# Second linear layer of a BitLinear feed-forward block in seven integer products per pair of row tiles

## The chip, the cores and the metric

One Trainium2 chip, eight cores. Each core computes one of the eight sequences of the batch by itself; nothing is exchanged between cores. The time is that of the slowest core in device microseconds (us). 2% either way counts as no change.

## The reference

One post-norm transformer layer over 8 sequences of 4096 rows of 1024 values in fp32. Attention without projections but for one matrix R, then a feed-forward block of two BitLinear layers (1024 to 4096 to 1024) with ternary weights and 8-bit activations. The setup also draws `R` as a normal 1024 x 1024 matrix divided by 1024, the weights as normal values times 0.02, and zero biases.

```python
def _L0_attn_ref(encoding, R):
    encR = jnp.einsum('bnd,de->bne', encoding, R)
    scores = jnp.einsum('bnd,bmd->bnm', encR, encoding)
    mask = jnp.where(jnp.tril(...), 0.0, -INF)
    A = jax.nn.softmax(scores + mask, axis=2)
    return jnp.einsum('bnm,bmd->bnd', A, encoding)

def bitlinear(x, W, b):
    w_scale = jnp.clip(jnp.mean(jnp.abs(W)), EPS, None)
    Wq = clip(round(W / w_scale), -1, 1) * w_scale
    x_scale = jnp.clip(jnp.max(jnp.abs(x), axis=-1, keepdims=True), EPS, None)
    xq = clip(round(x * (QB / x_scale)), -QB - 1, QB) * (x_scale / QB)
    return jnp.einsum('bnd,hd->bnh', xq, Wq) + b

x = _layernorm(x + _L0_attn_ref(x, R))
h = gelu(bitlinear(x, W1, b1))
x = _layernorm(x + bitlinear(h, W2, b2))
```

Two things follow from it. A scale of a weight matrix is the mean over the whole matrix, so every chunk of it has to be read once for the sum and again (or kept) for the rounding. And the two integer factors of a second linear, 8-bit hidden values and weights of -1, 0, 1, are exact, so sums and differences of them are exact too in a type with enough bits.

## The kernel before, in words

A row tile is 128 rows; there are NT = 32 of them in groups of four, taken in the order `ORDER` (groups 0, 1, 2, 4, 5, 6, 7, 3). Partitions are rows in most places. `big` and `med` are the two large regions of SBUF, `bank` the PSUM banks that rotate, `pav` the pair of banks in which an attention product or a second linear is summed, `junk` a place for results that nobody reads, `stats` the small columns.

**Attention.** POOL issues loads of the encodings with a cast to bf16 (four tiles, then the eight 128-row blocks of R, also cast, then the other 28 tiles). TensorE transposes encodings (`enc_transp`, copied out by VectorE in `enc_out`, L790), forms R times the encodings of a group (`enc_R_first`, L1066, for the first group; `enc_R` later, L1078), scores (L1094), transposes of the exponentials (L1056, copied out by ScalarE at L659), and the product with the encodings (`av`, L1119). ScalarE does the exponentials (L694) and scales each attention row into one of two staging buffers `ost` (`rows_out`, L703); POOL stores it to the DRAM tensor `y1pre_h` (L594), in its program behind all its loads of encodings. The scores of tile o come ahead of the product of tile o - 1.

**Weights, during attention.** Both matrices are 32 chunks of 128 x 1024 fp32. SP loads them into four slots (`wslot`), ScalarE sums absolute values (L644), VectorE rounds to -1, 0, 1 with two comparisons (L768, L770) into three small fp8 buffers `w8`, and SP stores these to DRAM (`w1q_h`, `w2q_h`). A slot is free for the next load when VectorE has read it. `W_PHASES` says in which positions of the order the steps fall: sums of W1 in 5 to 13, rounding of W1 mixed with sums of W2 in 14 to 22, rounding of W2 in 23 to 27; within a phase the steps are spread by the work of a tile (`w_due`).

**Change-over.** When the last group's R product is done, POOL loads the biases b1 and b2, the first stored rows and the encodings of those rows again (the residual). VectorE splits each bias in two bf16 parts (`bias_split`, L863 its first copy), adds the residual (`ysum`, L847), and prepares x of the first two tiles. SP reloads the rounded weights into SBUF. TensorE starts the first half of the first linear of tile 0 ahead of the attention product of the last tile.

**Feed-forward, one tile at a time.** For tile i TensorE runs half of `mm1(i)` (four bias matmuls L1175, then 32 matmuls of 512 columns, L1183), half of `mm2(i - 1)` (32 matmuls, L1202), and the other halves in the same manner; a pair of matmuls over four rows adds b2 at L1206. Between the eighths of `mm1(i)` it transposes the hidden values of tile i - 1 (L1151, with scale columns at L1153) and x of tile i + 1. ScalarE does the gelu of each 512 columns (L740), the copies of the transposes out of PSUM (L672) and the squares (L654, L752). VectorE takes the maximum of each 512 columns (`red`, L905), scales and rounds hidden values to int8 (`quant_h`, L913; small ones L919 to L923), adds the second linear onto the residual (`epi_a`, L943), forms the second norm (`epi_b`, `final` L964) and x of the tile after (`ysum`, `variance`, `xprep_a`, `xprep_b`). POOL computes the powers of -1/2 (L620), stores the output rows, and loads the rows and residual of the tile four ahead. There are NY = 6 row buffers `y1t`.

## Time and profile before

| | |
|---|---|
| median of 3 runs | 1707.26 us (1706.11 to 1845.78) |
| span of the profiled execution (slowest core) | 1702.1 us |
| spans of its eight cores | 1693.2 to 1702.1 us |
| granted TensorE clock, mean | 0.975 |
| busy: TensorE matmul, VectorE, ScalarE, POOL | 94%, 50%, 39%, 8% |
| HBM read, written | 126.68 MB, 41.94 MB |

The profile shows one core's execution. The span runs from its first to its last instruction. Busy shares are averages over two parts with different limits: attention with the weight steps, up to some 714 us, and the feed-forward part after it, where a tile takes about 30 us. Row labels name a source line of the kernel and the operation; numbers in brackets say how long an engine stood idle before the row, and what released it.

### The profile page before, as it was taken

The page shows a single profiled execution, that of the slowest core. Times are in us where ns is not written, and L with a number is a line of the kernel's source. Part 1 is how long each engine was busy: PE and PEld are TensorE (multiplying, and loading weights), DVE is VectorE, ACT ScalarE, POOL GpSimd, SP SyncE. Part 2 cuts the span into 40 slices and gives each one's busy share as a digit, 9 for nine tenths or more (in the row PEclk, how much of TensorE's full clock was granted, in tenths as well). Part 3 has the DMA queues.
Part 4 walks back from the last instruction along what each step waited for, and adds up shares of the span by engine and source line. Part 5 has one row for each costly group of instructions (what it writes and reads, how often), then busy time and mean ns, then how long its engine had stood idle before and what let it go on. Part 6 is the DMA issues. An engine that isn't in the chain of part 4 may idle for free.

```text
span 1702.1 us, 25447 instructions; the slowest of 8 cores (1693.2 to 1702.1 us)
## 1 busy us (share of the span) xinstructions
PE 1595.6 (94%) x8340; PEld 761.0 (45%) x8340; DVE 848.9 (50%) x1874; ACT 665.4 (39%) x1142; POOL 138.2 (8%) x238
## 2 busy tenths in 40 slices
PE   6599889999999996889999999999999999999995
PEld 3255444444445443334444444444444444444442
DVE  2233244554664632255655555565555556555542
ACT  1156543535423323334434343343434334343431
POOL 3100000000000000100100101010010101101000
PEclk9899989999999997899999999999999999999998
DMA  9955335665544418121111211111111111211000
GB/s 149 186 162 173 125 120 163 209 196 160 166 137 137 149 41 290 57 80 38 50 63 38 75 38 62 51 45 68 38 75 38 53 59 38 75 38 50 13 25 25
DMA packets 53778, 159.80 MB, mean 94 GB/s; under 512 B 6352, under 2 KB 14544, under 8 KB 53648
## 3 DMA queue, kind: packets, MB, share of 16 engines
q1 hardware_dynamic: 29232, 79.77, 15.2%
q0 software_dynamic: 24416, 78.39, 14.6%
q8 instruction: 70, 1.15, 0.3%
q14 instruction: 60, 0.49, 0.1%
HBM read 126.68 MB, written 41.94 MB: 99 GB/s over the span
## 4 chain that ended last, share of the span: by engine, by line
PE 83%; DMA 8%; issue 3%; ACT 3%; DVE 2%; POOL 1%; SPq 0%; DVEq 0%; ACTq 0%; POOLq 0%
PE bank L1183 26%; PE pav L1202 26%; PE bank L1094 10%; PE pav L1119 10%; PE bank L1078 5%; DMA big<-enc 3%; PE bank L1151 2%; DMA med<-enc 1%; DMA med<-w1t 1%; PE bank L1056 1%; ACT med L694 1%; PE bank L1175 1%; DMA y1pre_h<-med 1%; DMA med<-w2t 1%; PE pav L1206 1%
## 5 line engine op out<-in xcount | busy, mean ns | idle before, releaser
L1183 PE MATMUL bank<-big,med 128*128 128x512 fp8e4 x2048 | 478.8, 382 | 0.0
L1202 PE MATMUL pav<-big,med 128*128 128x512 fp8e4 x2048 | 452.3, 379 | 0.0
L740 ACT ACTIVATE big<-bank,stats 128x512 f32<-128x512 f32 x256 | 176.5, 691 | 550.0 <-PE bank L1183 550.0
L1202 PEld LDWEIGHTS pav<-big,med 128*128 128x128 bf16 x2048 | 199.0, 98 | 234.5
L1183 PEld LDWEIGHTS bank<-big,med 128*128 128x128 bf16 x2048 | 195.2, 98 | 223.8 <-issue 28.1
L905 DVE TENSOR_REDUCE stats<-big 128x1 f32<-128x512 f32 x256 | 175.2, 686 | 199.0 <-ACT big L740 198.2
L1094 PE MATMUL bank<-big,med 128*128 128x512 bf16 (+3 forms) x1152 | 254.4, 366 | 16.6 <-DVE med L805 14.2
L1119 PE MATMUL pav<-big,med 128*128 128x512 bf16 x1056 | 234.8, 381 | 19.1 <-ACT med L659 19.1
L672 ACT CAST med<-bank 128x1024 bf16<-128x1024 int8 x160 | 162.1, 1015 | 11.7 <-PE bank L1151 6.9
L1119 PEld LDWEIGHTS pav<-big,med 128*128 128x128 bf16 x1056 | 103.2, 98 | 140.4 <-issue 21.2
L1094 PEld LDWEIGHTS bank<-big,med 128*128 128x128 bf16 x1152 | 108.3, 99 | 120.6 <-issue 23.5
L805 DVE TENSOR_SCALAR_CACHE_REDUCE med<-bank 128x512 f32<-128x512 f32 x84 | 57.1, 689 | 115.7 <-PE bank L1094 112.6
L1078 PE MATMUL bank<-big,med 128*128 128x512 bf16 x448 | 100.8, 387 | 9.9 <-DVE big L790 9.9
L694 ACT ACTIVATE med<-bank,stats 128x512 bf16<-128x512 f32 (+3 forms) x60 | 35.7, 599 | 164.9 <-DVE stats L824 164.9
L913 DVE TENSOR_SCALAR big<-big,stats 128x1024 int8<-128x1024 f32 x128 | 95.6, 749 | 5.9 <-DVE stats L923 5.8
L659 ACT COPY med<-bank 128x1024 bf16<-128x1024 bf16 (+6 forms) x80 | 68.0, 862 | 58.2 <-PE bank L1056 57.9
L703 ACT ACTIVATE med<-pav,stats 128x1024 f32<-128x1024 f32 x32 | 35.4, 1105 | 133.8 <-PE pav L1119 99.4
L644 ACT ACTIVATE junk<-med 128x1024 fp8e4<-128x1024 f32 x64 | 67.5, 1054 | 51.6 <-DMA med<-w2t 38.9
L770 DVE SCALAR_TENSOR_TENSOR med<-med,stats 128x1024 fp8e4<-128x1024 f32 x64 | 82.2, 1285 | 6.7
L785 DVE CAST med<-bank 128x512 bf16<-128x512 f32 x59 | 40.6, 692 | 73.2 <-PE bank L1078 58.0
L1078 PEld LDWEIGHTS bank<-big,med 128*128 128x128 bf16 x448 | 44.2, 99 | 65.7 <-issue 15.4
L943 DVE SCALAR_TENSOR_TENSOR med<-pav,stats,med 128x1024 f32<-128x1024 f32 x32 | 41.1, 1284 | 61.0 <-PE pav L1206 61.0
(100 smaller groups left out, 1090.8 us busy)
## 6 DMA issues: line engine op xcount, KB each, us to landing
med<-w1t SPq DMA_DIRECT2D x60, 512.0 KB, 6.3
med<-w2t SPq DMA_DIRECT2D x60, 512.0 KB, 4.6
y1pre_h<-med POOLq DMA_DIRECT2D x32, 512.0 KB, 5.2
med<-y1pre_h POOLq DMA_DIRECT2D x32, 512.0 KB, 3.7
med<-enc POOLq DMA_DIRECT2D x32, 512.0 KB, 4.4
out<-med POOLq DMA_DIRECT2D x32, 512.0 KB, 3.0
big<-enc POOLq DMA_DIRECT2D x32, 256.0 KB, 16.5
w1q_h<-med SPq DMA_DIRECT2D x32, 128.0 KB, 4.2
```

Of the source, the lines that this page charges most:

```text
L644: q.activation(junk[:, :], wslot(c.slot), AF.Abs, saturate=False, accum_out=colab[j // 32][:, j % 32:j % 32 + 1]).then_inc(s_wabs, 1)
L659: q.copy(to, tbank(tb.slot[key])[:, 0:to.shape[1]]).then_inc(s_tc, 1)
L672: done = q.copy(to[:, 0:1024].rearrange("p (w r t) -> p w r t", w=2, r=4), b[:, 0:256].bitcast(I8).rearrange("p (w t r) -> p w r t", w=2, ...
L740: q.activation(hbig[:, 512 * sup:512 * (sup + 1)], bank[pf.slot[i, sup]][:, :], AF.Gelu, scale=s1c[:, i % 2:i % 2 + 1]).then_inc(s_g, 1)
L770: v.scalar_tensor_tensor(w8(j % 3), sl, wpt[w], w8(j % 3), ALU.is_gt, ALU.subtract, saturate=False).then_inc(s_wq, 1)
L905: v.reduce_max(habs[:, sup:sup + 1], hbig[:, 512 * sup:512 * (sup + 1)], axis=AXX, apply_absolute_value=True).then_inc(own.up(), 1)
L913: return v.tensor_scalar(hq8[:, 1024 * k:1024 * (k + 1)], hbig[:, 1024 * k:1024 * (k + 1)], ch, None, ALU.mult)
L1078: mm = t.matmul(ebank(m, e), Rsb(d)[:, 128 * e:128 * (e + 1)], efm(d, 512 * grp, 512 * (grp + 1)), start=(d == 0), stop=(d == 7))
L1094: mm = t.matmul(b[:, 0:w], encR(e)[:, 128 * (qi % 4):128 * (qi % 4 + 1)], efm(e, 512 * s, 512 * s + w), start=(e == 0), stop=(e == 7))
L1119: mm = t.matmul(pav[:, 512 * hf:512 * (hf + 1)], AT_sb(p)[:, 128 * n:128 * (n + 1)], etm(bb)[:, 512 * hf:512 * (hf + 1)], start=(last == 1 ...
L1183: mm = t.matmul(bank[pf.slot[i, sup]][:, :], xf[:, 128 * d:128 * (d + 1)], w1tb(d)[:, 512 * sup:512 * (sup + 1)], start=False, stop=(d == 7))
L1202: t.matmul(pav[:, 512 * hf:512 * (hf + 1)], hf_[:, 128 * c:128 * (c + 1)], w2tb(c)[:, 512 * hf:512 * (hf + 1)], start=(c == 0), stop=False)
```

## The change

**Second linear.** Two neighbouring tiles of the order make a pair. The hidden values of the pair and the weights are each seen as 2 x 2 blocks (tile by half of the 4096 hidden values; half of the hidden values by half of the 1024 outputs), and the product is formed in seven block products P1 to P7 of 16 matmuls each, in place of eight (`product`). VectorE makes four sums S1 to S4 of blocks of hidden values in fp16 (`fsums`), POOL makes four combinations of the weight blocks in fp8 during attention (`combine`), and each product is added onto the row buffers as it comes (`c11`, `u2`, `c21_first`, `c22_first`, `u3`, `c12`, `c21`; ScalarE copies P1 to `s1t`). Hidden values are copied out of PSUM to fp16; the scale columns that went with them, and the b2 matmuls, are gone.

**Residual and bias.** After a row is loaded, an accumulating DMA on POOL's queue adds the encoding (`enc_add`) and another adds b2 to it (`b2_add`). The first norm's moments come from `bn_stats`, where there were a sum, a square on ScalarE and a small chain.

**R** is loaded in fp32 by SP into the weight slots and the two row stages; VectorE casts the even blocks, each ahead of one `enc_out` of the first group, and ScalarE the odd ones.

**Queues.** Attention rows are stored from ScalarE's queue, one tile after `rows_out`; row loads and output stores are on SP's; stores of rounded weights on POOL's. A rounded chunk now stays in its slot until its store has landed. W2 is rounded in pairs of chunks, n and n + 16. There are eight row buffers. The positions of the weight phases move one or two tiles forward, and encoding transposes are spread over the eighths of a tile.

**What moves.** TensorE in the feed-forward part, before, a tile (`bank<-med 128x512 x4` the b1 matmuls, `bank` x8 an eighth of the first linear, `pav` the second linear):

```order
L1202 MATMUL pav<-big,med 128x512 x32
L1206 MATMUL pav<-med 128x512 x2
L1175 MATMUL bank<-med 128x512 x4
L1183 MATMUL bank<-big,med 128x512 x8
L1151 MATMUL bank<-med,big 128x128 x2
L1183 MATMUL bank<-big,med 128x512 x8
```

And now, the first half of a pair, from the transposes of the hidden values ahead of it (L1330) to P1 and P2 (L1404):

```order
L1330 MATMUL bank<-med 128x128 x2
L1355 MATMUL bank<-med 128x512 x4
L1363 MATMUL bank<-big,med 128x512 x8
...
L1363 MATMUL bank<-big,med 128x512 x8
L1404 MATMUL pav<-big 128x512 x16
L1355 MATMUL bank<-med 128x512 x4
L1363 MATMUL bank<-big,med 128x512 x8
L1330 MATMUL bank<-med 128x128 x2
L1332 MATMUL bank<-ident,med 128x128
L1363 MATMUL bank<-big,med 128x512 x24
L1404 MATMUL pav<-big 128x512 x16
```

A product of 16 stands between whole halves of the first linear; the transposes of hidden values of both tiles of a pair fall around them.

VectorE ahead of the scaling of hidden values, before (L857 to L964 the norms of other tiles, L905 the maxima, L913 the scaling):

```order
L857 SCALAR_TENSOR_TENSOR stats<-stats 128x1
L859 TENSOR_SCALAR stats<-stats 128x1
L962 TENSOR_TENSOR stats<-stats 128x1
L964 TENSOR_SCALAR med<-med,stats 128x1024
L905 TENSOR_REDUCE stats<-big 128x1 x4
L919 TENSOR_REDUCE stats<-stats 128x1
L921 TENSOR_SCALAR stats<-stats 128x1
L923 RECIPROCAL stats<-stats 128x1
L913 TENSOR_SCALAR big<-big,stats 128x1024
```

And now, ahead of the first tile of a pair (L1050 the four sums, L1118 the final scalings of two tiles, L1017 maxima, L1025 the scaling):

```order
L1050 TENSOR_TENSOR med<-med 128x2048
L1050 TENSOR_TENSOR big<-big,med 128x2048
L1050 TENSOR_TENSOR med<-med,big 128x2048
L1050 TENSOR_TENSOR med<-big,med 128x2048
L1116 TENSOR_TENSOR stats<-stats 128x1
L1118 TENSOR_SCALAR med<-med,stats 128x1024
...
L1017 TENSOR_REDUCE stats<-med 128x1
L970 BN_STATS stats<-med 128x6
...
L1055 SCALAR_TENSOR_TENSOR med<-med,stats 128x512
L1017 TENSOR_REDUCE stats<-med 128x1 x2
L1029 TENSOR_REDUCE stats<-stats 128x1
...
L1025 TENSOR_SCALAR med<-med,stats 128x1024
```

Sums, norms of two finished tiles and moments of a later one now stand in the queue ahead of one scaling.

VectorE at the start, before (L790 copies encoding transposes, L785 the first R product):

```order
L966 MEMSET stats 128x1
L790 COPY big<-bank 128x8x128 x4
L785 CAST med<-bank 128x512 x3
L785 CAST med<-pav 128x512
L808 TENSOR_REDUCE stats<-bank 128x1
```

And now (L1123 casts a block of R):

```order
L1120 MEMSET stats 128x1
L1123 CAST med<-med 128x1024
L915 COPY big<-bank 128x8x128
...
L1123 CAST med<-med 128x1024
L915 COPY big<-bank 128x8x128
L910 CAST med<-bank 128x512 x3
```

Four casts, each with a wait for its block of R, stand in turn with the four copies.

The diff, cut to what is spoken of:

```diff
-NY = 6
+NY = 8
+NP = NT // 2
...
-W_PHASES = [(5, 13, 0, 32), (14, 22, 32, W_MIXED), (23, 27, W_MIXED, 128)]
-SCALE_AT = (14, 23)
+W_PHASES = [(5, 12, 0, 32), (13, 20, 32, W_MIXED), (21, 27, W_MIXED, 128)]
+SCALE_AT = (13, 21)
...
+BLOCKS = {"B11": 0, "B21": 1, "T2": 2, "T1": 3, "T3": 4, "B22": 5, "N4": 6}
...
+            for d in range(8):
+                if d == 6:
+                    q.wait_ge(s_rcv, 1)
+                if d == 7:
+                    q.wait_ge(s_rca, 1)
+                q.dma_start(rstage(d), r_mat[128 * d:128 * (d + 1), :]).then_inc(s_rld[d], 16)
+                if d == 1:
+                    q.dma_start(mask_sb[:, :], maski[:, :]).then_inc(s_const, 16)
+                    q.dma_start(ones_sb[:, :], ones_i[:, :]).then_inc(s_const, 16)
+
+            q.wait_ge(s_rcv, 4)
+            q.wait_ge(s_rca, 4)
             q.wait_ge(s_encld[11 % 8], 16 * (11 // 8 + 1))
             for c, p in zip(W_LOADS, W_PREV):
                 if p is not None:
-                    kind, j, at_step = p.readers[-1]
-                    w_stores(W_QUANTS[at_step])
+                    kind, n = p.free
                     if kind == "sum":
-                        q.wait_ge(s_wabs, j + 1)
+                        q.wait_ge(s_wabs, n)
+                    elif kind == "hi":
+                        q.wait_ge(s_whi, n)
+                    else:
+                        q.wait_ge(s_wst[p.slot], 16 * n)
                 q.dma_start(wslot(c.slot), w_src(c.chunk)).then_inc(s_wld[c.slot], 16)
...
+            q.wait_ge(*av_done[NT - 1])
+            for k in range(2, 5):
+                y1_load(k)
+            q.wait_ge(s_ost[0], 16 * (NT // 2))
+            for k in range(5, 8):
+                y1_load(k)
+            for n in range(8, 14):
+                w2_load(n)
+            for n in range(NT):
+                q.wait_ge(s_out, n + 1)
+                q.dma_start(out[128 * ORDER[n]:128 * (ORDER[n] + 1), :],
+                            y1t(n % NY)).then_inc(s_outst[n % NY], 16)
+                if n % 2:
+                    for k in (n + 7, n + 8):
+                        if k < NT:
+                            y1_load(k)
...
+            def combine(c):
+                def blk(name):
+                    n = 7 if name == "B12" else BLOCKS[name]
+                    return whole(c)[:, 256 * n:256 * (n + 1)].bitcast(F8)
+                for to, x, y in (("T1", "B12", "B11"), ("T3", "B22", "B12"), ("T2", "B22", "T1"),
+                                 ("N4", "B21", "T2")):
+                    if to in ("T2", "N4"):
+                        q.wait_ge(own.sem, own.n)
+                    q.tensor_tensor(blk(to), blk(x), blk(y), ALU.subtract, saturate=False).then_inc(own.up(), 1)
+                q.wait_ge(own.sem, own.n)
+            def w_store(j):
+                c = W_STORES[j]
+                q.wait_ge(s_wq, j + 1)
+                if c.chunk < 32:
+                    r, n = divmod(c.chunk, 4)
+                    q.dma_start(w1q_h[128 * r:128 * (r + 1), 512 * n:512 * (n + 1)],
+                                whole(c)[:, 0:512]).then_inc(s_wst[c.slot], 16)
+                else:
+                    combine(c)
+                    n = c.chunk - 32
+                    q.dma_start(w2q_h[:, 128 * n:128 * (n + 1), :].rearrange("b p c -> p b c"),
+                                whole(c)[:, 0:1792].rearrange("p (b c) -> p b c", b=7)).then_inc(
+                                    s_wst[c.slot], 16)
+            def enc_add(k):
+                q.wait_ge(s_y1ld[k % NY], 16 * (k // NY + 1))
+                q.dma_start(y1t(k % NY), enc[128 * ORDER[k]:128 * (ORDER[k] + 1), :],
+                            accum_op=ALU.add).then_inc(s_xin[k % NY], 16)
+            def b2_add(k):
+                q.wait_ge(s_xq, k + 1)
+                q.dma_start(y1t(k % NY), b2r_i[:, :], accum_op=ALU.add).then_inc(s_b2[k % NY], 16)
...
+            for j in range(len(W_STORES)):
+                w_store(j)
+            q.wait_ge(s_nhalf, 1)
+            enc_add(0)
+            enc_add(1)
+            rstd_first(0)
+            rstd_first(1)
+            b2_add(0)
+            for s in range(NP + 2):
...
+            def rows_store(o):
+                j = o % 2
+                q.wait_ge(s_avfree, o + 1)
+                q.dma_start(y1pre_h[128 * ORDER[o]:128 * (ORDER[o] + 1), :], ost(j)).then_inc(s_ost[j], 16)
...
+            for d in range(1, 8, 2):
+                q.wait_ge(s_rld[d], 16)
+                q.copy(Rsb(d), rstage(d)).then_inc(s_rca, 1)
...
+                def rounded(h, x):
+                    v.wait_ge(s_wld[x.slot], 16 * x.nth)
                     v.wait_ge(own.sem, own.n)
...
+                if kind == "q1":
+                    rounded(0, c).then_inc(own.up(), 1)
                     v.wait_ge(own.sem, own.n)
-                    v.scalar_tensor_tensor(w8(j % 3), sl, wpt[w], w8(j % 3), ALU.is_gt,
-                                           ALU.subtract, saturate=False).then_inc(s_wq, 1)
+                    limited(0, w8(c)).then_inc(s_wq, 1)
+                elif kind == "qa":
+                    rounded(0, c).then_inc(own.up(), 1)
+                    rounded(1, other).then_inc(s_whi, 1)
+                else:
+                    v.wait_ge(own.sem, own.n)
+                    v.wait_ge(s_whi, j - 31)
+                    limited(0, staged(c, 0, 8, 7)).then_inc(own.up(), 1)
+                    limited(1, staged(c, 1, 6, 4)).then_inc(s_wq, 1)
...
+                lo, hi = ((0, 4), (4, 6), (6, 8))[part]
...
+            def fsums(p):
+                for name, x, op, y in (("S1", "A21", ALU.add, "A22"), ("S3", "A11", ALU.subtract, "A21"),
+                                       ("S2", "S1", ALU.subtract, "A11"), ("S4", "A12", ALU.subtract, "S2")):
+                    if name == "S1":
+                        v.wait_ge(s_tc, tc.index["h", 2 * p + 1, 3] + 1)
+                    if name == "S2":
+                        v.wait_ge(s_fsum, 4 * p + 1)
+                    if name == "S4":
+                        v.wait_ge(s_fsum, 4 * p + 3)
+                    v.tensor_tensor(fm(name), fm(x), fm(y), op).then_inc(s_fsum, 1)
+
+            def onto(i, half, part, acc=None):
+
+                v.wait_ge(own.sem, own.n)
+                return v.scalar_tensor_tensor(yh(i, half), part, s2c[:, i % 4:i % 4 + 1], yh(i, half), ALU.mult,
+                                              ALU.add, accum_out=acc)
...
+            def c11(p):
+                v.wait_ge(s_b2[2 * p % NY], 16 * (2 * p // NY + 1))
+                v.wait_ge(s_pr, 7 * p + 2)
+                onto(2 * p, 0, pav[:, 0:512], rB[:, 0:1]).then_inc(s_dr, 1)
...
+            for d, k in ((0, 0), (2, 1), (4, 2), (6, 3)):
+                v.wait_ge(s_rld[d], 16)
+                v.tensor_copy(Rsb(d), rstage(d)).then_inc(s_rcv, 1)
                 enc_out(k)
             encR_out(0)
...
+            for s in range(NP + 2):
+                a, b, p, done = 2 * s, 2 * s + 1, s - 1, 2 * s - 4
...
+                if s < NP:
+                    xprep_b(b)
+                if s >= 2:
+                    var_second(done)
+                    var_second(done + 1)
+                if 1 <= s <= NP:
+                    fsums(p)
+                if s >= 2:
+                    final(done)
+                    final(done + 1)
+                if s < NP:
+                    red(a, 0)
+                    if a + 2 < NT:
+                        moments(a + 2)
+                if 1 <= s <= NP:
+                    c21_first(p)
+                if s < NP:
+                    red(a, 1)
+                    red(a, 2)
+                    quant_h(a)
+                if 1 <= s <= NP:
+                    c11(p)
+                if a + 2 < NT:
+                    xprep_a(a + 2)
+                if 1 <= s <= NP:
+                    u2(p)
+                if a + 2 < NT:
+                    xprep_b(a + 2)
...
+            def product(p, name):
+                half, a, b, first = {
+                    "P1": (0, "A11", "B11", True), "P2": (0, "A12", "B21", False),
+                    "P6": (1, "S2", "T2", True), "P5": (0, "S1", "T1", True),
+                    "P7": (1, "S3", "T3", False), "P3": (0, "S4", "B22", False),
+                    "P4": (1, "A22", "N4", False)}[name]
...
+                for c in range(16):
+                    mm = t.matmul(pav[:, 512 * half:512 * (half + 1)], fm(a)[:, 128 * c:128 * (c + 1)],
+                                  w2b(b, c), start=(first and c == 0), stop=(c == 15),
+                                  skip_group_check=not first)
+                mm.then_inc(s_pr, 1)
...
+            for s in range(NP + 1):
+                a, b, p = 2 * s, 2 * s + 1, s - 1
+                if s:
+                    h_transp(a - 1, 0)
+                if s < NP:
+                    mm1(a, 0)
...
+                if s:
+                    product(p, "P1")
+                if s < NP:
+                    mm1(a, 1)
+                if s:
+                    product(p, "P2")
+                    product(p, "P6")
+                if s < NP:
+                    mm1(b, 0)
+                if s:
+                    product(p, "P5")
+                    product(p, "P7")
+                if s < NP:
+                    mm1(b, 1)
+                if s:
+                    product(p, "P3")
+                    product(p, "P4")
```

## Rows read from the trace of the kernel before

**Rows 1.** Busy by stretch: us, PE, PEld, DVE, ACT, POOL, granted clock, DMA share, GB/s.

```profile
209.00:436.00 227.00, 212.51 (x1194) 105.22 (x1193) 115.05 (x206) 100.51 (x196) 5.14 (x9) 0.97 0.54 173
...
1000.00:1300.00 300.00, 300.00 (x1506) 139.93 (x1505) 173.16 (x411) 123.06 (x193) 31.12 (x50) 1.00 0.14 53
```

**Rows 2.** Timeline at the start: start, duration, engine, operation; in brackets idle and releaser.

```profile
16.61 2.72 PE L1066 MATMUL bank<-big,med 128*128 128x512 bf16 x6 [1.05 <-DVE big L790]
...
68.25 1.06 POOL L594 DMA_DIRECT2D y1pre_h<-med  x2
...
80.31 1.11 ACT L703 ACTIVATE med<-pav,stats 128x1024 f32<-128x1024 f32 x1 [33.55 <-DMA y1pre_h<-med]
...
82.04 3.57 PE L1119 MATMUL pav<-big,med 128*128 128x512 bf16 x8 [17.85 <-ACT med L659]
```

**Rows 3.** Timeline, 611 to 664 us, VectorE and TensorE.

```profile
611.73 1.28 DVE L770 SCALAR_TENSOR_TENSOR med<-med,stats 128x1024 fp8e4<-128x1024 f32 x1
...
654.28 0.69 DVE L863 CAST med<-med 128x1024 bf16<-128x1024 f32 x1 [30.16 <-DMA med<-b2r_i]
...
663.24 3.57 PE L1094 MATMUL bank<-big,med 128*128 128x512 bf16 x8 [14.18 <-DVE med L805]
```

**Rows 4.** Busy by stretch, where the feed-forward part fills (columns as rows 1).

```profile
700.00:740.00 40.00, 26.08 (x117) 11.08 (x115) 10.55 (x24) 11.60 (x16) 4.31 (x8) 0.83 0.25 92
```

**Rows 5.** Timeline of TensorE over one tile of the feed-forward part.

```profile
1009.34 0.39 PE L1206 MATMUL pav<-med 4*128 4x512 bf16 x2
1009.88 1.90 PE L1183 MATMUL bank<-big,med 128*128 128x512 fp8e4 x8
...
1017.73 7.07 PE L1202 MATMUL pav<-big,med 128*128 128x512 fp8e4 x32
1024.73 0.40 PE L1175 MATMUL bank<-med 4*128 4x512 bf16 x4
1025.06 3.63 PE L1183 MATMUL bank<-big,med 128*128 128x512 fp8e4 x16
...
1039.25 0.39 PE L1206 MATMUL pav<-med 4*128 4x512 bf16 x2
```

**Rows 6.** Groups by line and shape: count | busy us, mean ns | idle before, releaser.

```profile
L905 DVE TENSOR_REDUCE stats<-big 128x1 f32<-128x512 f32 x256 | 175.2, 686 | 199.0 <-ACT big L740 198.2 <-issue 0.8
L847 DVE SCALAR_TENSOR_TENSOR med<-med 128x1024 f32<-128x1024 f32 x32 | 39.2, 1226 | 12.0 <-DMA med<-enc 8.7
L790 DVE COPY big<-bank 128x1024 bf16<-128x1024 bf16 x32 | 21.8, 687 | 15.1 <-PE bank L1044 14.8
L913 DVE TENSOR_SCALAR big<-big,stats 128x1024 int8<-128x1024 f32 x128 | 95.6, 749 | 5.9 <-DVE stats L923 5.8
L740 ACT ACTIVATE big<-bank,stats 128x512 f32<-128x512 f32 x256 | 176.5, 691 | 550.0 <-PE bank L1183 550.0
L672 ACT CAST med<-bank 128x1024 bf16<-128x1024 int8 x160 | 162.1, 1015 | 11.7 <-PE bank L1151 6.9 <-PE bank L1153 4.8
L654 ACT ACTIVATE junk<-med 128x1024 fp8e4<-128x1024 f32 x32 | 35.4, 1107 | 6.9 <-DVE med L847 6.9
L964 DVE TENSOR_SCALAR med<-med,stats 128x1024 f32<-128x1024 f32 x32 | 26.0, 813 | 3.5
L620 POOL TENSOR_TENSOR stats<-stats 128x1 f32<-128x1 f32 x32 | 17.9, 558 | 507.0 <-DVE stats L955 507.0
```

**Rows 7.** DMA issues: tile, queue, operation and count, KB each, median us to landing.

```profile
med<-w1t SPq DMA_DIRECT2D x60, 512.0 KB, 6.3
...
med<-y1pre_h POOLq DMA_DIRECT2D x32, 512.0 KB, 3.7
...
w1q_h<-med SPq DMA_DIRECT2D x32, 128.0 KB, 4.2
```

**Rows 8.** DMA queues from 50 to 64 us: packets, MB, share of 16 engines.

```profile
q0 software_dynamic: 917, 1.67, 76.1%
q1 hardware_dynamic: 333, 1.18, 28.7%
```

806 lines of the change are left out of this document (410 added, 396 removed).

## The prediction

> **What bounds the kernel now.** I read the busy times by stretch first. From 1000 to 1300 us TensorE is busy 300 us of 300 at a granted clock of 1.00, its 2.4 GHz level, with VectorE at 58% and the DMA engines at 14% [rows 1]: in the feed-forward part, 30 us per row tile, only TensorE's own work can be saved. From 209 to 436 us, where the weights are summed and quantised, it is busy 212.5 of 227 us at clock 0.97. That is 14.5 us idle and some 7 us more at the lower level, 21 us lost.
>
> Then the waits, to see which end last. TensorE stood 17.85 us at 64 to 82 us [rows 2]. Read the four rows upwards: the first stores of attention rows were issued by POOL at 68.25, behind all its encoding loads; the first landed 12 us later; ScalarE, which needed that staging buffer, went on at 80.31 after 33.55 us. It stood 14.18 us again before 663.24, because VectorE sat 30.16 us on the bias b2, whose load POOL had queued behind a row store [rows 3]. Where the feed-forward part fills, from 700 to 740 us, it was busy 26.1 of 40 us [rows 4], 14 idle.
>
> The median of the runs, 1707.3 us, is 5.2 us above the profiled span of 1702.1. I sum against the span and add 5.2.
>
> **The change, part by part.**
>
> *Seven products.* A row tile's second linear is 64 matmuls; 32 took 7.00 us [rows 5], 0.219 us each. A pair now takes 7 x 16 = 112 in place of 128: 16 x 0.219 = 3.50 us less. The b2 pair of matmuls goes: between second and first linear TensorE needs 0.54 us with it (1009.34 to 1009.88) and 0.33 without (1024.73 to 1025.06) [rows 5], 0.21 us per tile. With two scale transposes that go too, at some 0.05 us, 4.0 us per pair, 16 pairs: **-64 us**. It lies on TensorE, the bound, so it counts in full if nothing takes its place.
>
> What could is VectorE's chain ahead of the transposes of hidden values of the first tile of a pair. Put t = 0 where the previous P4 ends. TensorE: transposes 0.2, half a first linear 8.0, P1 3.5, the other half 7.6, P2 and P6 7.0, then a bias and eight matmuls, 2.1: it asks for hidden values at 28.4. VectorE waits for two squares on ScalarE that sit behind gelus and copies: the third gelu can start at 6.5, then gelu 0.7, copy 1.0, square 1.1, gelu 0.7 and square 1.1 [rows 6] end at 11.1. Then on VectorE: variance 0.4 (two small operations), four sums over 2048 values, two final scalings 2.1 (0.81 each and small ones), one maximum over 2048 (2.3: 512 cost 0.686 and two inputs of 1024 some 1.23 [rows 6], so 0.54 per further 512), moments 1.9 (two passes over 512 and small ones; no row has them, and the maximum over 512 is the nearest), one half-row sum 0.7, two maxima over 1024 2.4, small ones 0.8, the first scaling 0.75. Without the four sums that ends at 22.5.
>
> So the sums decide: they have 5.9 us. No row has a two-input operation with 16-bit operands alone. The low end is 1.23 us each: a 16-bit copy of 1024 took 0.687, as long as 512 fp32 values, and 2048 values of 16 bits are the bytes of the 1024 fp32 that the two-input L847 handled in 1.226 [rows 6]. The high end is 2.29, one element per cycle as in all fp32 rows. I take 1.23, since the 16-bit row shows the doubling: 27.4, 1.0 us to spare. For semaphores and misses I add 0.4 us per pair, **+6 us**. The stages behind have over 2 us each: the residual's DMA adds have most of a period, and POOL's power (0.56 us [rows 6]) ahead of the next tile is due some 3 us after the 3.7 us load [rows 7] that it stands behind.
>
> *Start.* R comes on SP's queue in fp32, and VectorE copies its even blocks in turn with the first encoding copies: the fourth, for which all of the first encR waits, now stands behind block 6. From 50 us four fp32 loads on SP's queue ran against POOL's encoding loads; they moved 1.18 MB in at most 10 us [rows 8], 0.12 MB/us. Seven blocks of 0.524 MB at that rate, begun at 1.5 us, end at 32; with two copies of 0.69 the first encR starts at 33.6 instead of 16.6 [rows 2], **+17 us** (if those loads needed all 14 us of the row, 45 and +30). The row stores move to ScalarE's queue, one tile after the rows: the 17.85 us go, with the slow eight matmuls behind them (3.57 us for 1.75): **-19.7 us**. What is late next is the first encR itself. Net -3.
> The row gives SP's queue 28.7 of 104.8 points of the engines' time there, against 76.1 of POOL's. The Trainium skill, "DMA: Bandwidth & Descriptors", section on queues, rings and completion order, has each DMA engine take turns between its queues packet by packet, which for like packets means halves. By that rule block 6 would land at 23 us and the sum be 9 us lower; the row says otherwise, as long as both had work.
>
> *Quantising.* A slot is free only when its quantised chunk has landed, not when it was read. The loop was a load of 6.3 us, 2.1 on VectorE and 0.4 for the issue: 8.8; now 6.3 + 1.8 + 0.6 + 4.2 (the store) + 0.4 = 13.3 [rows 7]. W1's 28 loaded chunks share two slots (sums use the others): 14 x 13.3 + 15 for the ends = 201 us. TensorE's work there, tiles 13 to 20, is 816 matmuls x 0.219 = 179, some 190 with transposes. Behind a late VectorE it has about 9 us of the attention product before the next scores need it. So 10 to 20 us are lost, as before (21 [rows 1]): **0**, from -20 (all of that, as the encoding transposes are now spread a tile earlier) to +25 (that much again).
> W2 goes in pairs: loads side by side 6, rounding 1.5, the next free place on VectorE 4, limiting 1.5 (1.28 [rows 3]), four POOL subtractions, store 5.6 (4.2 [rows 7] and a third more for two at once), issue 0.4. POOL has only 128x1 rows, 0.56 [rows 6]; I take 1.3 each, that plus the 0.69 of VectorE for 512 (ends 0.56 and 3, four times VectorE's). 24 us per two pairs x 7 = 169, plus 20 for the first two, against 216 us of TensorE in tiles 21 to 27: hidden, **+4** for bunching at tile ends (0 to +30).
>
> *Change-over.* b2's split goes, b1 comes before the W1 loads on SP, but VectorE now waits for all weight stores and the first residual. The last quantisation ended at 613.0 [rows 3]; POOL's 5.2 and 0.6 for the issue, landing 4.2, then the row load 0.4 + 3.7, the add 0.5 + 6 (ends: 3.7, one load, and 7.4, two in a row [rows 7]) and moments 2: some 636, where TensorE stalled only from 649 (14.18 before 663.24). So 14.2 us and the slow matmuls behind (3.57 for 1.75) go: **-16**; what is late next has 13 us.
>
> *Filling and draining.* At the first pair the moments wait for a row load and an add after the last attention product: a load and an add in a row where one load was, 4 us more, of which the gelus of the first tile, now ahead of the last rows, give 2 back: 16 us against the 14 of before: **+2**. At the end P1 to P4 have no first linear between them and wait for each other's sums: **+5**.
>
> Sum: -64 + 6 - 3 + 0 + 4 - 16 + 2 + 5 = -66: span 1636, time **1641 us** (0.96).
>
> **Rivals.**
> *Sums at one element per cycle* (2.29 us): hidden values at 31.7, TensorE stalls 3.3 us in each pair, 53 us in place of the 6: **1688**. For it: every fp32 two-input row. Against: the 16-bit copy. Chance 0.11.
> *Slot loops bind, slower.* If load, store and waiting for VectorE's place take 23 us in place of 13.3 (twice the load and the store of [rows 7] is 21), W1 needs 14 x 23 + 15 = 337 us where tiles 13 to 20 had 190 + 21 + 9 to hide in: +117 less 10 already counted: **1748**. Break-even is at 16.1 + 68/14, near 20 us. For it: that stretch already lost 21 us with the shorter loop [rows 1]. Against: load and store rows add up to 13.3. Chance 0.07.
> *The weight stretches lose some more*, by POOL's subtractions nearer 3 us or stores that bunch: +32: **1673**. Chance 0.12.
> The Trainium skill, "SBUF — State Buffer", has GpSimd and VectorE's two-port operations shut each other out for a whole instruction; no row here shows it, and it would belong to this case.
> *Better*: R at half the bandwidth and the 21 us of before mostly gone: **1616**. Chance 0.10.
> The forecast has 0.60, its own range 1622 to 1660.
>
> **Numbers.** 2%, about what a measurement of this kernel can tell from no change, is 1673 and 1741. Faster: 0.60 + 0.10 + half of 0.12 = 0.76; within: 0.06 + 0.11 = 0.17; slower 0.07. The range 1612 to 1692 leaves out the slot case, the ends of the better case and of the slow sums, some 0.16 together.
>
> **What would show it.** A pair's period in steady state of 55.8 to 56.5 us at clock 1.00 (59.8 before); TENSOR_TENSOR over 2048 near 1.23 us; the first encR matmul near 34 us; no wait at 64 to 82 or 649; waits on weight loads that reach TensorE by less than 25 us. Wrong would be a regular stall ahead of the hidden values' transposes, VectorE rows over 2 us for the sums, or TensorE idle for tens of us at tiles 13 to 27.

## The result, and the profile after

The changed kernel took 1662.85 us in the median, against 1707.04: a ratio of 0.974, 95% interval 0.972 to 0.976, so faster by 2.6%. The forecast was 1641 (0.96), with a range of 1612 to 1692. The direction and the range held; the likeliest case's own range (1622 to 1660) was missed by 3 us, because one term of the sum was off by some 50 us and others made up for part of it. The profiled execution has a span of 1659.6 us, 42.5 less than before. In some runs the cores of one die show a lower granted clock and take longer; where the median of an experiment holds such a run, its lowest runs are given beside it. Two lines of its page, the span and the busy times of the engines:

```profile
span 1659.6 us, 24742 instructions; the slowest of 8 cores (1646.6 to 1659.6 us)
...
PE 1535.5 (93%) x7922; PEld 736.9 (44%) x7988; DVE 925.3 (56%) x1791; ACT 645.5 (39%) x1066; POOL 238.1 (14%) x276
```

TensorE has 352 matmuls fewer (7988 weight loads, PEld, after 8340; 66 of the matmuls' own records are missing) and is still 93% busy; where it is not, time was lost anew. To see where, both timelines can be laid side by side at an instruction that occurs once per row tile of the attention part: the matmul that adds the mask to the last scores. Its start in us, read from the timelines of TensorE (slowest core of each kernel; "position" is the place in the order of tiles):

| position | before | changed | difference |
|---|---|---|---|
| 0 | 35.0 | 49.7 | +14.7 |
| 5 | 88.0 | 84.0 | -4.0 |
| 12 | 182.8 | 177.8 | -5.0 |
| 14 | 220.8 | 238.3 | +17.5 |
| 20 | 383.3 | 432.6 | +49.3 |
| 23 | 462.0 | 505.7 | +43.7 |
| 28 | 622.2 | 664.0 | +41.8 |
| 31 | 685.8 | 710.3 | +24.5 |
| end of span | 1702.1 | 1659.6 | -42.5 |

So the start gave 5 us, the stretch in which W1 is rounded lost 50 or more, W2's stretch gave a few back, the change-over gave 17, and the feed-forward part and the end gave 67.

**The feed-forward part.** Busy time by stretch, in the columns of [rows 1], for 1000 to 1300 us, and (second row) for the W1 stretch, to which the text comes below:

```profile
1000.00:1300.00 300.00, 300.00 (x1496) 140.66 (x1495) 213.71 (x411) 124.98 (x180) 39.15 (x42) 1.00 0.31 71
...
178.00:457.00 279.00, 222.50 (x1155) 107.76 (x1174) 102.08 (x215) 105.18 (x209) 18.98 (x34) 0.91 0.47 146
```

TensorE is still busy 300 of 300 us, as in [rows 1], while VectorE went from 173 to 214 us and the DMA share from 0.14 to 0.31. The timeline of one pair, TensorE and VectorE (start, duration, operation; the last row lies nine pairs later):

```profile
1063.76 0.38 PE L1330 MATMUL bank<-med 128*128 128x128 f32 x2
1071.97 3.62 PE L1404 MATMUL pav<-big 128*128 128x512 fp8e4 x16
1075.14 1.23 DVE L1050 TENSOR_TENSOR med<-med 128x2048 f16<-128x2048 f16 x1
1090.16 0.90 DVE L1025 TENSOR_SCALAR med<-med,stats 128x1024 int8<-128x1024 f32 x1 [0.17 <-DVE stats L1033]
1092.11 0.38 PE L1330 MATMUL bank<-med 128*128 128x128 f32 x2
...
1574.44 3.62 PE L1404 MATMUL pav<-big 128*128 128x512 fp8e4 x16
```

P1 of two pairs, nine apart, starts 502.47 us apart: 55.83 us per pair, where two tiles took 59.82 [rows 5]. Counted from the end of P4, where the transposes behind it start (1063.76), the four sums begin at 11.4, the first scaling of hidden values ends at 27.3, and TensorE asks for it at 28.35.

**The start, the filling, the end.** Three timelines of the changed kernel: the cast of R's block 6 and the first R product; the waits of TensorE for hidden values where the feed-forward part fills; and the last two output stores on SP's queue.

```profile
31.14 0.69 DVE L1123 CAST med<-med 128x1024 bf16<-128x1024 f32 x1 [4.94 <-DMA med<-r_mat]
...
32.69 1.86 PE L1245 MATMUL bank<-big,med 128*128 128x512 bf16 x4 [12.09 <-DVE big L915]
...
760.29 0.66 PE L1330 MATMUL bank<-med 128*128 128x128 f32 x2 [10.45 <-DVE med L1025]
...
782.57 0.66 PE L1330 MATMUL bank<-med 128*128 128x128 f32 x2 [4.64 <-DVE med L1025]
...
1655.38 1.55 SPq L625 DMA_DIRECT2D out<-big  x2
```

The first R product starts at 32.69 against 16.61 [rows 2]; the wait of 17.85 us of [rows 2] is not there any more, and neither is the one of 14.18 us of [rows 3].

**The W1 stretch.** It is the second of the two rows by stretch above, from position 12 to 21. For the kernel before, the same work:

```profile
182.00:411.00 229.00, 211.62 (x1183) 104.69 (x1182) 107.03 (x198) 105.20 (x207) 5.14 (x9) 0.96 0.51 164
```

TensorE was idle 56.5 us instead of 17.4, and its work took 11 us longer, at a granted clock of 0.91 instead of 0.96. One link of the chain of waits there (start, duration, what), in the changed kernel:

```profile
255.40 2.94 DMA w1q_h<-med
258.40 0.33 SPq L588
258.82 5.68 DMA med<-w2t
...
265.60 0.19 ACT junk L722
265.79 0.67 ACT med L763 x2
...
266.60 11.19 PE bank L1257 x40
```

Read it downwards: the store of a rounded W1 chunk has to land; only then SP issues the next W1 load, into the slot that the store has freed (258.40), and behind it a chunk of W2 for the sums (258.82), whose own slot was free; ScalarE's sum waits for that chunk; the exponentials stand behind the sum; and TensorE, 4.29 us idle, waits for them. The first four chunks of W2 stand closer: they go into slots of W1 chunks kept from the sums and wait for those stores themselves. In the chain around the first of them TensorE stands 7.83 us before 205.89, for a copy of transposed exponentials behind the sum. Over the whole chain the store of rounded chunks has 22.5% of the stretch and the W1 loads 16.7%. A second kind of link goes through VectorE, which rounds at fixed places between scores: rounding, store, load, rounding in the same slot again. Between 290 and 338 us seven such rounds took 9.2 to 16.2 us, 12.4 in the mean.

ScalarE's sums by line, before and changed (count | busy us, mean ns | idle before them and what ended most of it), show how late these neighbours became:

```profile
L644 ACT ACTIVATE junk<-med 128x1024 fp8e4<-128x1024 f32 x64 | 67.5, 1054 | 51.6 <-DMA med<-w2t 38.9
L722 ACT ACTIVATE junk<-med 128x1024 fp8e4<-128x1024 f32 x64 | 67.6, 1056 | 158.6 <-DMA med<-w2t 153.7
```

### The profile page after: what moved, and what is told of

It is laid out like the page before. It is cut to its first block, busy times and chain, and to the rows that moved or that the text cites. A ratio compares the mean times of both kernels' runs of the same rounds, so it can differ in the third digit from the quotient of the medians.

```text
span 1659.6 us, 24742 instructions; the slowest of 8 cores (1646.6 to 1659.6 us)
## 1 busy us (share of the span) xinstructions
PE 1535.5 (93%) x7922; PEld 736.9 (44%) x7988; DVE 925.3 (56%) x1791; ACT 645.5 (39%) x1066; POOL 238.1 (14%) x276
## 3 DMA queue, kind: packets, MB, share of 16 engines
q0 software_dynamic: 17408, 53.49, 17.4%
## 4 chain that ended last, share of the span: by engine, by line
PE 81%; DMA 11%; DVE 3%; issue 3%; ACT 1%; DVEq 0%; ACTq 0%; SPq 0%; POOLq 0%; another core or an unknown queue 0%; POOL 0%
PE bank L1363 26%; PE pav L1404 23%; PE pav L1297 10%; PE bank L1273 10%; PE bank L1257 6%; DMA w1q_h<-med 4%; DMA med<-w1t 3%; PE bank L1330 2%; DMA med<-r_mat 2%; DMA med<-w2t 2%; PE bank L1232 1%; PE bank L1355 1%; PE bank L1245 1%; DVE med L880 1%; DVE med L883 1%
## 5 line engine op out<-in xcount | busy, mean ns | idle before, releaser
L1363 PE MATMUL bank<-big,med 128*128 128x512 fp8e4 x1024 | 239.8, 383 | 0.0
L1363 PE MATMUL bank<-big 128*128 128x512 fp8e4 x1024 | 239.5, 382 | 0.0
L1404 PE MATMUL pav<-big,med 128*128 128x512 fp8e4 x1024 | 228.8, 379 | 1.1 <-DVE big L1055 1.1
L787 ACT ACTIVATE big<-bank,stats 128x512 f32<-128x512 f32 x128 | 87.9, 687 | 303.4 <-PE bank L1363 219.0
L1404 PE MATMUL pav<-big 128*128 128x512 fp8e4 x768 | 173.6, 379 | 0.9 <-ACT med L861 0.9
L1297 PEld LDWEIGHTS pav<-big,med 128*128 128x128 bf16 x1056 | 103.5, 98 | 123.2 <-issue 4.3
L1273 PEld LDWEIGHTS bank<-big,med 128*128 128x128 bf16 x1152 | 109.3, 100 | 106.0 <-issue 8.7
L1404 PEld LDWEIGHTS pav<-big,med 128*128 128x128 f16 x1024 | 100.1, 98 | 119.0 <-issue 2.0
L1363 PEld LDWEIGHTS bank<-big,med 128*128 128x128 bf16 x1024 | 97.7, 99 | 109.2 <-issue 11.4
L1363 PEld LDWEIGHTS bank<-big 128*128 128x128 bf16 x1024 | 97.7, 99 | 108.0 <-issue 10.0
L722 ACT ACTIVATE junk<-med 128x1024 fp8e4<-128x1024 f32 x64 | 67.6, 1056 | 158.6 <-DMA med<-w2t 153.7
L787 ACT ACTIVATE med<-bank,stats 128x512 f32<-128x512 f32 x128 | 87.9, 687 | 93.3 <-PE bank L1363 93.3
L1404 PEld LDWEIGHTS pav<-big 128*128 128x128 f16 x768 | 75.0, 98 | 91.5 <-issue 1.3
L880 DVE TENSOR_SCALAR med<-med,stats 128x1024 int8<-128x1024 f32 x64 | 58.8, 919 | 88.1 <-DMA med<-w1t 71.7
L1017 DVE TENSOR_REDUCE stats<-big 128x1 f32<-128x1024 f32 (+1 forms) x48 | 75.5, 1575 | 51.9 <-ACT big L787 51.5
L685 POOL TENSOR_TENSOR stats<-stats 128x1 f32<-128x1 f32 x32 | 31.2, 975 | 424.2 <-DVE stats L1109 424.2
```

What stands on the lines that cost most here:

```text
L722: q.activation(junk[:, :], wslot(c.slot), AF.Abs, saturate=False, accum_out=colab[j // 32][:, j % 32:j % 32 + 1]).then_inc(s_wabs, 1)
L787: q.activation(hbig(i)[:, 512 * sup:512 * (sup + 1)], bank[pf.slot[i, sup]][:, :], AF.Gelu, scale=s1c[:, i % 2:i % 2 + 1]).then_inc(s_g, 1)
L880: return v.tensor_scalar(wtmp(h), wslot(x.slot), wsi[w], None, ALU.mult)
L1017: v.reduce_max(habs[:, part:part + 1], hbig(i)[:, 512 * lo:512 * hi], axis=AXX, apply_absolute_value=True).then_inc(own.up(), 1)
L1273: mm = t.matmul(b[:, 0:w], encR(e)[:, 128 * (qi % 4):128 * (qi % 4 + 1)], efm(e, 512 * s, 512 * s + w), start=(e == 0), stop=(e == 7))
L1297: mm = t.matmul(pav[:, 512 * hf:512 * (hf + 1)], AT_sb(p)[:, 128 * n:128 * (n + 1)], etm(bb)[:, 512 * hf:512 * (hf + 1)], start=(last == 1 ...
```

## The experiments

Three theories for the W1 stretch stood at the outset. The **slot theory**: the loss comes from holding a slot until its store has landed, with SP's queue standing still behind it. The **copies theory**: ScalarE's sums now stand between copies that TensorE waits for. The **phase theory**: the W1 steps were moved from nine positions into eight. A measure that does not depend on the phases is the time from the mask matmul of position 12 to that of position 23: 279.2 us before, 327.9 in the changed kernel.

**Own buffers for W1's rounded chunks.**

```diff
-        store(c)
+        stores.append(c)
+        c.free = ("q1", len(stores))
...
-                    limited(0, w8(c)).then_inc(s_wq, 1)
+                    limited(j % 3, w8(j).bitcast(F8)).then_inc(s_wq, 1)
```

> W1's rounded chunks go to three small buffers of their own, as before the change, and a W1 slot is free when VectorE has rounded it; all else as changed. Three theories for the 50 us that the changed kernel lost between the mask matmuls of positions 12 and 21 (279.4 us there, 228.5 before). Slot theory (a slot is held until its store has landed, and SP's queue stands still behind that): this stretch returns to 225 to 240 us, VectorE's 71.7 us of waiting for W1 loads falls to about 35 as before, time 1610 to 1625. Copies theory (ScalarE's sums now stand between the copies of transposed exponentials, and their loads are late for other reasons, bandwidth for one): the 37 us that TensorE waited for these copies stay for the larger part, time over 1645. Phase theory (the W1 steps were moved into eight positions instead of nine): a stretch of at least 255 us, time over 1635.

Measured: 1617 us in its two lowest runs, 1628 in the median, span 1615.9; 235.5 us from position 12 to 21, and 284.0 to position 23. What SP's queue waited for in the W1 stretch (total us, times, longest), first in the changed kernel, then with the buffers:

```profile
SPq L587 <- DMA w1q_h<-med: 232.8, 32, 25.0
```

```profile
SPq L589 <- DVE med L889: 171.2, 31, 20.8
SPq L585 <- ACT junk L728: 22.2, 13, 4.4
```

The queue now waits for the rounding, which it must, and no store is in its way. That it stands still is nothing new: in the kernel before it waited 192.7 of the 229 us from 182 to 411, for sums and roundings. What the hold adds is the store at the end of each wait, 4.1 us in the median from issue to landing. VectorE's waits for W1 loads fell from 71.7 to some 31 us, as before. The slot theory's numbers came; the other two are out as main causes. ScalarE still waited 106.5 us for W2's chunks, but TensorE's waits for the copies fell from 37.2 to 15.1 us.

**Sums behind the exponentials.**

```diff
                             rows_store(o - 2)
-                        one_sum()
```

> ScalarE takes its weight sums of a tile all together behind the exponentials, as before the change, and none between the copies of transposed exponentials; slots as changed. Copies theory, or slot theory where the late load reaches TensorE by ScalarE alone: the 29.6 and 7.6 us that TensorE waited for the copies in positions 12 to 21 go, time 1622 to 1635. Slot theory where VectorE's places are the path: VectorE still waits 60 to 75 us for W1 loads, TensorE's waits move to the scores, time 1650 to 1665. Phase theory: 1655 to 1665.

Measured: 1650.9 in the lowest two runs, median 1653.6; 316.0 us from position 12 to 23, 12 less than changed. From 100 to 500 us TensorE's waits for the copies came to 31.2 us after 37.2 in the changed kernel, so they neither went nor moved to the scores, and VectorE's waits for W1 loads rose from 71.7 to 83.9:

```profile
PE bank L1231 <- ACT med L727: 31.2, 8, 7.9
...
DVE med L879 <- DMA med<-w1t: 83.9, 15, 12.3
```

So the sums' places among the copies account for some 12 us of the loss. The rest stays with the slots as they are; that VectorE's places take over the ScalarE path's part is what its longer waits suggest, and no run tries it by itself.

**The phases of before.**

```diff
-W_PHASES = [(5, 12, 0, 32), (13, 20, 32, W_MIXED), (21, 27, W_MIXED, 128)]
-SCALE_AT = (13, 21)
+W_PHASES = [(5, 13, 0, 32), (14, 22, 32, W_MIXED), (23, 27, W_MIXED, 128)]
+SCALE_AT = (14, 23)
```

> Weight phases as before the change (5 to 13, 14 to 22, 23 to 27; scales at 14 and 23), the rest as changed. Phase theory: the W1 stretch loses nothing against before, time 1615 to 1630. Slot theory: the loop of a slot stays at 13 us, 14 of them and the ends some 200 us, and the stretch has a tile's work (24 us) more to hide it in: 20 to 25 us come back there; W2's pairs have 160 us of TensorE's work in five positions for some 189 us of loop, and give 10 to 30 us back: time 1645 to 1675.

Measured: 1636.5, between the two ranges. From position 12 to 23 it took 293.6 us, 34 less than changed; from 23 to 28 162.9, 4.6 more, and from 28 to 31, the change-over, 53.4, 7.1 more. I had expected 20 to 25 and 10 to 30. So the phases gave back more than the one tile's work (24 us) that the shorter phase had taken, and W2 took 11.7, the low end of what I had worked out. At the change-over TensorE waits again, in its timeline:

```profile
664.46 3.57 PE L1273 MATMUL bank<-big,med 128*128 128x512 bf16 x8 [4.35 <-DVE med L930]
```

**Both.** The buffers and the phases of before together (the two diffs above):

> Both remedies of the W1 stretch: own buffers for W1's rounded chunks, and the phases of before. If the held slots were the whole cause and nine positions only gave their loop room, the phases add nothing: 1612 to 1622, as with the buffers alone, or up to 10 us more for W2's pairs in five positions. If the shorter phase costs by itself, 1600 to 1610.

Measured: 1611.4, its three lowest runs within 0.5 us: 6 less than with the buffers alone, which by itself is little, as the kernel before differs by 3 us between the two series of runs (1705.9 and 1709.0). The positions say more: 267.7 us from 12 to 23, 16 less than with the buffers alone; from 23 to 28 166.0, 8 more, and from 28 to 31 48.4, 2 more. The time lies just below the range of the theory that the slots are the whole cause (1612 to 1622) and 1.4 us above that of a cost of the shorter phase (1600 to 1610). The phases are therefore a small cause of their own, beside the slots, and for the larger part paid back at W2 and the change-over.

**The counter-test: the hold in the kernel before.**

```diff
                     if kind == "sum":
                         q.wait_ge(s_wabs, j + 1)
+                    elif j < 32:
+                        q.wait_ge(s_wst[j % 3], 16 * (j // 3 + 1))
```

> The kernel before the change, with one wait more: SP loads into a slot that held a chunk of W1 for rounding only when that chunk's store has landed (SP's queue stands still until then). Nothing else. Slot theory, the counter-test: the stretch between the mask matmuls of positions 13 and 22, 234 us before and 255 in the changed kernel with the same nine positions, grows by 15 to 30 us, time 1720 to 1737. Rival, that the hold costs only together with the new phases, queues or order of sums: 1703 to 1712.

Measured: 1751.0, ratio 1.025 (1.022 to 1.027), 41 us slower than before. Position 13 to 22 took 279 us, 45 more; I had expected 15 to 30, so the sign and the place came, and my size was again too small. What SP and VectorE waited for between 180 and 500 us:

```profile
SPq L554 <- DMA w1q_h<-med: 135.3, 32, 7.5
SPq L552 <- ACT junk L646: 95.2, 13, 17.4
SPq L538 <- DVE med L772: 48.3, 6, 25.0
...
DVE med L770 <- DMA med<-w1t: 110.3, 22, 13.7
```

Neither the new phases, nor the new queues, nor the order of the sums is needed: one wait on 32 loads makes a loss of this size.

**R by POOL, with the cast.** SP's eight loads of R, the casts on VectorE and ScalarE go out, POOL's come back behind four encodings:

```diff
-            for k in range(NT):
+            for k in range(4):
+                enc_load(k)
+            for d in range(8):
+                q.dma_start(Rsb(d), r_mat[128 * d:128 * (d + 1), :]).then_inc(s_rld[d], 16)
+            for k in range(4, NT):
                 enc_load(k)
...
```

> R is loaded by POOL with a cast to bf16, behind the first four encodings, as before the change, and no engine casts it; row stores and all else as changed. My sum put this part of the change at +17 us and the move of the row stores at -19.7. If both stand by themselves: first R product at 16 to 18 us instead of 32.7, time 1645 to 1650. Rival, that the first 80 us are bound by the encoding loads: the first product starts as early, but TensorE then waits for encodings (or their copies) and the mask matmul of position 8 comes within 4 us of the changed kernel's 120.8: time 1658 to 1665.

Measured: 1648.5 and 1650.9 in the two lowest runs, 1658.2 in the median. On core 0 (clock 0.975 in this run, 0.976 in the changed kernel's) the first R product starts at 15.62, here in the timeline of TensorE:

```profile
15.62 2.72 PE L1232 MATMUL bank<-big,med 128*128 128x512 bf16 x6 [1.05 <-DVE big L907]
```

Position 7 comes at 81.8 us against 97.5, and position 31 at 696.5 against 710.3: 15.8 us gained, of which 13.8 arrive. The +17 of the prediction was real, and the encoding loads did not take it back.

**The two queues alone, in the kernel before.** Row stores on ScalarE's queue one tile later, output stores on SP's:

```diff
+            def rows_store(o):
+                j = o % 2
+                q.wait_ge(s_avfree, o + 1)
+                q.dma_start(y1pre_h[128 * ORDER[o]:128 * (ORDER[o] + 1), :], ost(j)).then_inc(s_ost[j], 16)
```

> The kernel before the change, with attention rows stored from ScalarE's queue one tile later and output rows stored from SP's; nothing else. The first: no wait of 17.85 us at 64 us, -18 to -20 us up to position 8. The second, for the end of the program: before, the last store was issued at 1690.4, had landed by 1693.2 and the span ended at 1702.1; changed, 1655.4 and 1659.6. If the 9 idle us at the end come with a last store on POOL's queue, they go here too: 2 to 5 us from the last issue to the end, time 1676 to 1681. Rival: they belong to the program's end whatever the queue (the changed kernel had something else behind it): 10 us or more from the last issue to the end, time 1685 to 1690.

Measured: 1679.05 and 1679.7 in the two lowest runs, 1683.8 in the median, a ratio of 0.986 and so less than the 2% that count; span 1677.5. TensorE has no wait from 55 to 75 us, and position 8 comes at 104.9, 18.6 us earlier: the first half as expected. The end lies between the two theories. The last output store, in the timeline of POOL's queue before, and of SP's queue here:

```profile
1690.40 0.58 POOL L626 DMA_DIRECT2D out<-med  x1 [1.74 <-DVE med L964]
```

```profile
1669.80 0.33 SPq L570 DMA_DIRECT2D out<-med  x1
```

From there to the end of the span are 7.7 us; it was 11.7 before (1690.4 to 1702.1) and is about 3 in the changed kernel, where the row at 1655.38 holds two stores and the second stands behind a scaling that ends at 1656.5. So 4 us of these 8.7 come with the queue; where the other 4.7 come from stays open.

**Two sums more.**

```diff
                     if name == "S1":
+                        for _ in range(2):
+                            v.tensor_tensor(fm(name), fm(x), fm(y), op).then_inc(own.up(), 1)
+                            v.wait_ge(own.sem, own.n)
```

> The changed kernel with two sums over 2048 values more per pair on VectorE (S1 is formed three times). In the changed kernel's trace hidden values of the first tile of a pair are scaled 27.15 us after P4 and TensorE asks for them at 28.35. If this chain is the one that ends next, as the prediction had it, 2.6 us more make 29.75, and TensorE waits 1.4 us ahead of the transposes of each of 15 pairs: a pair's period of 57.2 instead of 55.8, time 1680 to 1687. Rival: VectorE has 30% of a pair free and the operations behind give way: a period of 55.8 to 56.0, time 1661 to 1666.

Measured: 1687.65, 25 us (1.5%) more than changed and 0.65 above the expected range. What TensorE waited for from 800 to 1600 us; in the changed kernel this list is empty:

```profile
PE bank L1334 <- DVE med L1025: 20.9, 13, 1.9
```

Thirteen waits, 1.6 us in the mean, ahead of the hidden values' transposes and nowhere else, and 57.58 us from one to the next (1100.43 to 1158.01). In the changed kernel VectorE is 71% busy in this part and yet has hardly more than a microsecond to spare in the one place that counts.

**A kernel that beats both.** Buffers and R by POOL:

> Both of the edits that gained: W1's rounded chunks in three buffers of their own, and R by POOL with the cast, behind the first four encodings; all else as changed. If the two losses stand apart (the start 16 us, the W1 stretch 47), the first R product starts at 16 to 18 us, the stretch between the mask matmuls of positions 12 and 21 takes 230 to 240 us, and the time is 1617 - 14 = 1600 to 1606. If an earlier start only moves into the weight stretches, because the loads of weights begin no earlier than the loads of encodings end, 1612 to 1618.

Measured: 1603.2, ratio 0.940 (0.938 to 0.941); the first R product starts at 15.0, and position 12 to 21 takes 234.6 us. The two losses stand apart. And with the phases of before as well:

> The changed kernel with own buffers for W1's rounded chunks, R by POOL with the cast, and the weight phases of before. With the buffers the phases were worth 6 us; if that stands beside the earlier start: 1594 to 1600. If the earlier start took it already: 1601 to 1606.

Measured: 1596.9, ratio 0.934 (0.931 to 0.937), 66 us below the changed kernel in the median. Its page:

```profile
span 1596.0 us, 24822 instructions; the slowest of 8 cores (1580.4 to 1596.0 us)
...
PE 1529.6 (96%) x7988; PEld 733.6 (46%) x7988; DVE 924.2 (58%) x1787; ACT 641.8 (40%) x1062; POOL 242.6 (15%) x284
```

## Why the prediction was right or wrong

Term by term, forecast and measured, in us against the span before:

| term | forecast | measured | from |
|---|---|---|---|
| seven products | -64 | -64 | 16 x (59.82 - 55.83) |
| pair stalls | +6 | 0 | no wait of TensorE from 800 to 1600 us |
| start | -3 | -5 | position 12 |
| W1 stretch | 0 | +49 | position 12 to 23, 327.9 - 279.2 |
| W2 pairs | +4 | -2 | position 23 to 28 |
| change-over | -16 | -17 | position 28 to 31 |
| filling | +2 | +4 | 20.2 us idle from position 31 to 800 us, 16.5 before |
| end | +5 | -7 | the rest of the 67 us |

- **Seven products.** The working held: 4.0 us per pair forecast, 3.99 measured, in full, since TensorE stayed the bound.
- **The sums on VectorE.** The chain was worked out to end at 27.4 us and TensorE to ask at 28.4; it ended at 27.3, and TensorE asked at 28.35. The four sums took 1.22 to 1.23 us each, the low end of the bounds, and the maximum over 2048 values 2.28 for a forecast of 2.3. The rival with 2.29 us per sum fell; the two extra sums show that its mechanism was real. The 0.4 us per pair added for misses was not there.
- **Start.** Both halves came as worked out: first R product at 32.69 (33.6 forecast), the row stores' wait gone. The experiments priced them apart: 15.8 us lost with R, 18.6 won with the stores (forecast 17 and 19.7). From 2 to 30 us the two queues had 51.2% and 50.8% of the engines' time, though the trace of before had made me doubt halves. This agrees with the rule of the Trainium skill ("DMA: Bandwidth & Descriptors", section on queues, rings and completion order) that an engine takes turns between its queues packet by packet. But SP's half moved only 3.78 MB in these 28 us, 0.135 MB/us, so block 6 was cast at 31.14, near what the row's rate of 0.12 gave, and not at 23: that estimate of mine needed 0.17 MB/us (seven blocks in 21.5 us).
- **The step that failed: "Quantising", the term for W1.** It was put at 0, from -20 to +25; it cost 49 us. Its first half, the loop of a slot, was right: 13.3 us forecast, 12.4 measured in the mean of seven. Its second half was wrong: I set 14 loops against TensorE's work plus a margin, as if a late slot could cost only what the loops exceed that sum by. In the trace SP's one queue stands still until the slot's store has landed (32 waits, 232.8 us in all, in part for the rounding that the store follows), and with it the loads for the sums. All but the first four of these have slots of their own, and SP waited for a sum only once, 4.5 us; yet ScalarE waited 153.7 us for them, after 38.9 before. Their lateness reaches TensorE by ScalarE's copies and exponentials, the rounding's lateness by VectorE's scores. The idle pieces added up to 39 us more than before, and the work between them took some 11 us longer, at a granted clock of 0.91. That the hold does it is shown from both sides: without it the 49 us fall to 5 (284.0 against 279.2), and put into the kernel before it costs 45. How much of it is the loop of a slot and how much the loads behind it in the queue, no run separates. The rival "slot loops bind" had the place and the mechanism, but only from loops of 20 us on; it needed no longer loop. (By the prediction's own numbers the 16.1 in its break-even is 15.4, the 230 us to hide in less 15, by 14; "near 20" stays.) The rival "weight stretches lose some more" had nearly the size (+32), but its causes, POOL's subtractions and W2's stores, were not the ones: a subtraction took 1.14 us (forecast 1.3), and from position 23 to 28 nothing was lost. The sign that the prediction had named for being wrong here, TensorE idle for tens of us at tiles 13 to 27, came. With the other terms as forecast, 49 us more would have put the time at 1690, the very edge of the range; that it came out at 1663 is luck: the end and the stalls, above all, cost less than forecast.
- **Change-over.** The wait of 14.18 us went, with the slow matmuls behind it: VectorE waits 5.36 us for b1, where b2 cost 30.16. But what is late next had not the 13 us given to it: VectorE is done with the first moments 3.03 us before the scores that it takes next, at 680.46, and with the phases of before a wait of 4.35 us is back.
- **End.** Two of the last products did wait for a copy or a sum of an earlier one, 0.88 and 1.11 us, 2.0 for the 5 forecast. That the span ends 3 us after the last store and not 11.7 was no term of my sum, though the issue at 1690.40 and the span's end stood in the trace of before; 4 us of it are the queue's, the rest is open.

## What to carry to other kernels

When a buffer is made to hold a result until its store has landed, price not the loop of that buffer alone but every instruction that the waiting queue issues behind it: one in-order queue makes strangers late. Before a wait is called hidden, name the two or three engines whose program order would carry it on, and ask whether the lost pieces can be made up later; in the fixed order here they were not. And where a hidden chain has a microsecond to spare, work it out to the tenth: here the sum over some 25 instructions held to 0.1 us.

## What the runs showed of the hardware that I had not expected

The prediction said that no row shows GpSimd and VectorE shutting each other out, as the Trainium skill has it ("SBUF — State Buffer", section on who interferes with whom). Both kernels show something that fits. In the changed one, POOL's power over one column, twice per pair (timeline of POOL):

```profile
1073.72 0.54 POOL L685 TENSOR_TENSOR stats<-stats 128x1 f32<-128x1 f32 x1 [24.20 <-DVE stats L1109]
1075.33 1.44 POOL L685 TENSOR_TENSOR stats<-stats 128x1 f32<-128x1 f32 x1 [1.07 <-DVE stats L1109]
```

The first takes 0.54 us, the second 1.44, and it falls on the first of VectorE's four sums (1075.14, 1.23 us, above). On the pair after it is the same. When the second starts, 1.04 us of that sum are left, and it ends 0.40 us behind the sum. It costs nothing here, since the final scalings that need it stand behind four sums. The trace of before had it too, and I had overlooked it: the power of the first norm (L582) took 0.92 us in each of the twelve tiles from 820 to 1180 us, beside a scaling of 1024 values that lies within it (L964, 0.81 us), and that of the second norm (L620) 0.56, beside a maximum (L905). That the port is the cause was not tried.
